# A selective scan's product in SBUF instead of PSUM, beside a stream of gathers

## The chip, the cores and the metric

The kernel runs on 1 core of one Trainium2 chip. The metric is the device time of one execution in microseconds (us); lower is better. Engines are named as in the profile: PE (TensorE, with PEld its weight loads), DVE (VectorE), ACT (ScalarE), POOL (GpSimd) and SP (SyncE, which issues DMAs). Each engine runs its own instructions in order; semaphores order them against each other.

## The reference

Four residual blocks follow each other on an image pair `x` of shape (2, 32, 64, 64), float32: `x = x + block(groupnorm(x))`. The first is a normalisation with bicubic maps, the second an aggregation over 3x3 neighbours with a small feed-forward net. The third and the fourth matter here.

Block three is a selective scan over each image's 4096 pixels as tokens, with 64 inner channels d and 16 states n:

```
dt, Bm, Cm = split(u @ W_xproj.T)          # u: (b, L, 64); Bm, Cm: (b, L, 16)
delta = softplus(dt @ W_dt.T + b_dt);  A = -exp(A_log)
h = exp(delta * A) * h + (delta * u) * Bm  # per token, state (64, 16)
y = sum over n of h * Cm
y = (y + u * D) * silu(z);  out = y @ W_out.T
```

Block four is a deformable 3x3 convolution: a plain convolution gives 9 offset pairs and 9 masks per pixel; the image is sampled bilinearly at the 9 places, weighted, and multiplied by a 32 x 288 matrix.

## The kernel before, in words

Blocks one and two run on both images at once, and so does the layer norm of block three. Then the images are staggered: image 0's scan comes first, and its deformable convolution runs beside image 1's scan.

**The scan.** The 16 states are 8 pairs (`PAIRS`); a pair's two states with 64 channels fill 128 partitions. The tokens come in 4 chunks of 1024 (`CHUNK`). Names in the code: `dl` is delta, `du` = delta * u, `dA` = exp(delta * A) (two slots, j % 2), `hs` the states of a chunk, `carry` the last column of each pair, `dBC` (two slots) the product h * C. `du`, `dA`, `hs` and `dBC` all lie in the SBUF tensor `scratch`, and the trace names them so. PE copies a row of B or C to 64 partitions with a selector matrix (`broadcast`, L969), into PSUM banks 0 and 1 for B and 2 and 3 for C. `add_states` (L984) sums `dBC` over the pair's two states and all pairs into banks 4 and 5, `start_y` (L977) puts u * D there first.

For image 1, `scan_vector` gives DVE everything but exp: `du` (L1020) once a chunk, then for each pair j the product with B (L1024), the scan over the tokens (L1027), the copy of the last column (L1029), and the product with C (L1032); at a chunk's end `gate` (L1016) multiplies y with silu(z). ACT computes `dA` (L1008), `scan_tensor` is PE's side. For image 0, the functions `helped_...` do the same work with another split: ACT copies B to SBUF (L1059), POOL makes the product with `du` (L1071), and DVE's scan is L1085. The change leaves these alone.

**The gathers.** For block four, an image's samples are rows of 4 corners by 32 channels of a `corner_table` in DRAM, built by `prepare`. A group is 128 pixels, so an image has 32 groups, numbered 0 to 31 for image 0 and 32 to 63 for image 1. `group_gather` (L733) issues 9 indirect DMAs a group from POOL, one for each tap, 576 in all; their row numbers come from an SBUF tensor (`idx_all`, for later groups `idx_slot`). `got` has 5 slots, so POOL may be 5 groups ahead of `group_weigh` on DVE: a copy of the next row numbers (L741, behind the wait for the group's 9 gathers), the product with the weights (L744), and three additions (L748, L751, L754). `group_transpose` (L761) and `group_multiply` (L777, L779) are PE's part, `group_copy` and `group_out` ACT's.

**The order around the change.** It is written by hand. In image 1's scan, `between` sets five groups a chunk into all three engines' programs, at the pairs j in `TURN_AFTER = (0, 2, 3, 5, 7)`: on DVE behind the pair, on PE and ACT within it. So groups 4 to 23 are weighed in this stage, and the other groups of image 0 stand in `project` before it and in `prepare` behind it. Between two groups DVE runs pairs 1 and 2, pair 3, pairs 4 and 5, pairs 6 and 7, and then the gate, `du` and pair 0. The semaphores of the change count up: `b_psum` and `c_psum` (a broadcast is there), `b_used` (the product with B is made), `h_done` (the scan is done), `hc_done` (the product with C is made), `y_done` (`add_states` is done). `tell` signals an instruction's end and makes DVE itself wait for it.

Of the kernel before, what the change touches and what calls it, by code (L numbers as in the profile page):

```python
# [15 lines left out]
ALU = mybir.AluOpType  # L16
# [11 lines left out]
PAIRS = DS // 2  # L28
# [56 lines left out]
def build(nc, x, mats, vecs, wts, bic, anchors, base, sel, out):  # L85
    ctx = ExitStack()
    with ctx:
        def sb(name, shape, dt=F32):
            return ctx.enter_context(nc.sbuf_tensor(name, shape, dt))

        def sem(name):
            return ctx.enter_context(nc.semaphore(name))
# [18 lines left out]
        def banks(first, n, rows=slice(0, P)):  # L111

            return PS[rows, first:first + n, :].rearrange("p b n -> p (b n)")

        def tell(engine, ins, signal, n=1):

            ins.then_inc(signal, 1)
            engine.wait_ge(signal, n)
# [553 lines left out]
        def chunk_buffer(k, n=1):  # L672
            return scratch[:, k * CHUNK:(k + n) * CHUNK]

        dl = XN[:, 0, :]
        du = chunk_buffer(0)

        def resid(c):
            return chunk_buffer(2 + c % 2)

        hs = chunk_buffer(3)
        dA = chunk_buffer(4, 2).rearrange("p (s n) -> p s n", s=2)
        dBC = chunk_buffer(6, 2).rearrange("p (s n) -> p s n", s=2)
        parts = sb("parts", [96, L], BF16)
        prime = sb("prime", [P, 16])
        carry = sb("carry", [P, PAIRS])
# [3 lines left out]
        sc = {n: sem("scan_" + n) for n in ("b_psum", "c_psum", "b_used", "exp_done", "h_done", "hc_done", "y_done", "y_used",  # L690
                                            "dbu_done", "du_done",
                                            "o_psum")}
# [269 lines left out]
        def broadcast(pe, i, j, which, first, waited):  # L962


            i, j = i + j // PAIRS, j % PAIRS
            if waited:
                pe.wait_ge(*waited)
            for n in range(2):
                last = nc.tensor.matmul(PS[:, first + n, :], selb[:, which, j, :],  # L969
                                        parts[:, bass.ds(i * CHUNK + n * BANK, BANK)], start=True, stop=True)  # L970
            last.then_inc(sc["c_psum" if which else "b_psum"], 1)

        def start_y(pe, i, c):

            pe.wait_ge(sc["y_used"], c + 1)
            for n in range(2):
                nc.tensor.matmul(PS[:, 4 + n, :], diagD[:, :], u[:, bass.ds(i * CHUNK + n * BANK, BANK)],  # L977
                                 start=True, stop=False)

        def add_states(pe, c, j):  # L980

            pe.wait_ge(sc["hc_done"], c * PAIRS + (j + 2))
            for n in range(2):
                last = nc.tensor.matmul(PS[:, 4 + n, :], wt[:, W_SUM:W_SUM + P], dBC[:, j % 2, n * BANK:(n + 1) * BANK],  # L984
                                        start=False, stop=(j == PAIRS - 1))
            last.then_inc(sc["y_done"], 1)

        def scan_tensor(pe, i, c, between=nothing, ends=False):

            for j in range(PAIRS):  # L990
                s = c * PAIRS + j
                if j in TURN_AFTER:
                    between(TURN_AFTER.index(j))
                broadcast(pe, i, j, 1, 2, (sc["hc_done"], s + 1))
                if j:
                    add_states(pe, c, j - 1)
                else:
                    start_y(pe, i, c)
                if not ends or j + 1 < PAIRS:
                    broadcast(pe, i, j + 1, 0, 0, (sc["h_done"], s + 3))  # L1000
            add_states(pe, c, PAIRS - 1)

        def scan_scalar(act, i, c, between=nothing):
# [9 lines left out]
        def gate(v, tok, c):  # L1013

            v.wait_ge(sc["y_done"], c * PAIRS + (PAIRS + 2))
            nc.vector.tensor_tensor(zy[:, tok], banks(4, 2), zy[:, tok], ALU.mult).then_inc(sc["y_used"], 1)  # L1016

        def scan_vector(v, i, c, between=nothing):
            tok = bass.ds(i * CHUNK, CHUNK)
            vchain(v, nc.vector.tensor_tensor(du, dl[:, tok], u[:, tok], ALU.mult))  # L1020
            for j in range(PAIRS):
                s = c * PAIRS + j
                v.wait_ge(sc["b_psum"], s + 1)
                tell(v, nc.vector.tensor_tensor(banks(0, 2), du, banks(0, 2), ALU.mult), sc["b_used"], s + 2)  # L1024
                v.wait_ge(sc["exp_done"], s + 1)
                v.wait_ge(sc["hc_done"], s + 1)
                tell(v, nc.vector.tensor_tensor_scan(hs, dA[:, j % 2, :], banks(0, 2), carry[:, j:j + 1], ALU.mult, ALU.add),  # L1027
                     sc["h_done"], s + 3)
                nc.vector.tensor_copy(carry[:, j:j + 1], hs[:, CHUNK - 1:CHUNK])  # L1029
                v.wait_ge(sc["c_psum"], s + 1)  # L1030
                v.wait_ge(sc["y_done"], s + 1)
                nc.vector.tensor_tensor(dBC[:, j % 2, :], hs, banks(2, 2), ALU.mult).then_inc(sc["hc_done"], 1)  # L1032
                if j in TURN_AFTER:
                    between(TURN_AFTER.index(j))
            gate(v, tok, c)
# [226 lines left out]
        with nc.Block() as block:  # L1262
# [35 lines left out]
            @block.tensor  # L1298
            def _(pe):
                project_tensor(pe, 0)  # L1300
                pe.wait_ge(pr["parts_ready"], 1)
                broadcast(pe, 0, 0, 0, 0, (pr["r_read"], 3))
                pe.wait_ge(pr["parts_ready"], 4)
                broadcast(pe, 0, 1, 0, 0, (sc["b_used"], 2))
                broadcast(pe, 0, 0, 1, 2, None)
                with nc.tensor.Fori(0, NCHUNK - 1) as i:
                    helped_tensor(pe, i)
                helped_tensor(pe, NCHUNK - 1, ends=True)
                output_tensor(pe, 0)
                prep[0][1](pe)  # L1310
                project_tensor(pe, 1, lambda k: tensor_turn(pe, k))
                pe.wait_ge(pr["parts_ready"], 8)
                broadcast(pe, 0, 0, 0, 0, (sc["b_used"], NCHUNK * PAIRS + 1))
                with nc.tensor.Fori(0, NCHUNK - 1) as i:
                    scan_tensor(pe, i, i + NCHUNK, lambda k: tensor_turn_in_loop(
                        pe, 0, i * TURNS + (IN_SCAN + k), i * TURNS + (IN_SCAN + k)))
                scan_tensor(pe, NCHUNK - 1, 2 * NCHUNK - 1, lambda k: tensor_turn(pe, IN_PREPARE - TURNS + k), ends=True)
                output_tensor(pe, 1)
                prep[1][1](pe, lambda k: tensor_turn(pe, IN_PREPARE + k))
                for G in range(IN_PREPARE + 3, REST):  # L1320
                    tensor_turn(pe, G)
                pe.wait_ge(l3["resid_in"], 32 * B)
                with nc.tensor.Fori(0, (B * GROUPS - REST) // SLOTS) as i:
                    for k in range(SLOTS):
                        tensor_turn_in_loop(pe, 1, i * SLOTS + (REST + k), i * SLOTS + (REST - GROUPS + k))
                for G in range(B * GROUPS, B * GROUPS + 2):
                    tensor_turn(pe, G)
# [22 lines left out]
            def _(v):  # L1350
# [19 lines left out]
                with nc.vector.Fori(0, NCHUNK) as i:  # L1370
                    vchain.enter(i, 1)

                    def turn(k):
                        G = i * TURNS + (IN_SCAN + k)
                        group_weigh(v, G, (IN_SCAN + k) % SLOTS, i + (IN_SCAN + k) // SLOTS)

                    scan_vector(v, i, i + NCHUNK, turn)
# [157 lines left out]
```

## Time and profile before

| what | value |
|---|---|
| median of 3 runs | 1226.37 us (1224.44 to 1229.01) |
| profiled execution | 1224.44 us, its span 1222.6 us |
| busy, share of the span | DVE 59%, POOL 58%, PE 50%, ACT 22% |
| image 0's scan | about 234 to 412 us |
| first gather of image 0, of image 1 | 454.0 us, 842.56 us |
| image 1's scan | about 512 to 752 us |

The span runs from the first to the last instruction. Busy time counts what an engine's instructions lasted, not what it waited. A gather's duration in the rows is the time that POOL spends on issuing it; the DMA itself lands later, 2.5 us behind the issue in the median. "Issue" as a releaser is time in which the engine waited for nothing that the profile shows. A line like "x4" merges instructions of one kind, and its second number is then the time from the first's start to the last's end.

### The profile page before, as it was taken

Reading aid. Unit: us, or ns where it says so; the run is one execution under the profiler, and the core shown is the slowest. Engines: PE = TensorE matmul, PEld = TensorE weight load, DVE = VectorE, ACT = ScalarE, POOL = GpSimd, SP = SyncE. Lnnn points to the kernel's source line nnn. Section 1 sums busy time; section 2 is a strip of 40 time slices with the busy share of each in tenths; the row PEclk is TensorE's granted clock in tenths of the full one; section 3 lists DMA queues with packets and bytes.
Section 4 is the critical chain, followed back from the end, with each engine's and each line's share of the span. In section 5 each row is a group of like instructions: output and inputs, shape, how many; then the busy total and the mean of one; then the engine's idle time right before and its main releaser. Section 6 shows DMA issues by size and latency. Waiting matters only on the chain.

```text
span 1222.6 us, 7461 instructions
## 1 busy us (share of the span) xinstructions
PE 614.4 (50%) x1884; PEld 293.1 (24%) x1884; DVE 726.2 (59%) x894; ACT 268.3 (22%) x357; POOL 708.6 (58%) x627
## 2 busy tenths in 40 slices
PE   3333676666776577457575865543323323323323
PEld 1121222222222123223232432222212212212212
DVE  4989733798998756789898988561221221221221
ACT  1110043844343136413131311110000000000000
POOL 0227000154355117877777777777777777777774
PEclk9656887788878779788787778855555555555555
DMA  3000006000000061111111112732111111111121
GB/s 101 0 0 0 1 26 137 1 0 0 0 0 1 14 137 50 41 52 47 49 48 50 50 51 59 171 77 56 51 51 52 52 51 52 49 52 52 52 67 36
DMA packets 21877, 56.13 MB, mean 46 GB/s; under 512 B 10176, under 2 KB 10432, under 8 KB 20608
## 3 DMA queue, kind: packets, MB, share of 16 engines
q0 software_dynamic: 18432, 37.79, 11.6%
q1 hardware_dynamic: 2992, 16.76, 6.2%
q10 hardware_dynamic: 432, 1.33, 0.4%
q8 instruction: 9, 0.15, 0.0%
q14 instruction: 12, 0.10, 0.0%
HBM read 42.21 MB, written 5.24 MB: 39 GB/s over the span
## 4 chain that ended last, share of the span: by engine, by line
POOL 49%; issue 18%; DVE 11%; PE 4%; DMA 2%; ACT 2%; POOLq 0%; DVEq 0%; ACTq 0%; SPq 0%
POOL got L733 47%; DVE scratch L1085 7%; POOL got L1071 1%; DVE scratch L1090 1%; POOL scratch L1071 1%; DMA corner_table<-scratch 1%; PE PS L841 1%; PE PS L842 1%; PE PS L850 1%; PE PS L984 1%; DMA XN<-ln_g 1%; PE PS L1162 0%; PE PS L609 0%; PE PS L860 0%; PE PS L1107 0%
## 5 line engine op out<-in xcount | busy, mean ns | idle before, releaser
L733 POOL DMA_INDIRECT got<-corner_table,idx_slot x486 | 486.4, 1001 | 148.1 <-issue 148.1
L741 DVE COPY idx_slot<-idx_all 128x9 uint32 (+1 forms) x64 | 11.1, 174 | 339.1 <-DMA got<-corner_table,idx_slot 282.1
L761 PE MATMUL PS<-mat,colg 128*128 128x128 f32 x256 | 63.9, 397 | 282.2 <-DVE colg L754 279.5
L984 PE MATMUL PS<-scratch,wt 128*128 128x512 f32 x256 | 146.7, 702 | 53.0 <-DVE scratch L1090 50.5
L733 POOL DMA_INDIRECT got<-corner_table,idx_all x90 | 95.5, 1062 | 75.7 <-DMA corner_table<-scratch 48.6
L1071 POOL TENSOR_TENSOR scratch<-scratch 128x1024 f32<-128x1024 f32 x16 | 41.8, 2613 | 160.3 <-ACT scratch L1059 136.4
L969 PE MATMUL PS<-parts,selb 96*128 (+1 forms) x256 | 87.0, 448 | 87.2 <-DVE scratch L1027 70.7
L777 PE MATMUL PS<-colT,wt 128*32 128x128 f32 x512 | 109.9, 387 | 27.9 <-ACT colT L767 27.9
L761 PEld LDWEIGHTS PS<-mat,colg 128*128 128x128 f32 x256 | 41.3, 199 | 307.9 <-DVE colg L754 297.8
L767 ACT ACTIVATE colT<-PS 128x512 f32<-128x512 f32 x64 | 38.2, 596 | 311.2 <-PE PS L761 311.2
L777 PEld LDWEIGHTS PS<-colT,wt 128*32 128x32 f32 x512 | 72.9, 154 | 70.5 <-ACT colT L767 36.6
L744 DVE TENSOR_TENSOR prodg<-got,coef 128x1152 f32<-128x1152 f32 x64 | 86.7, 1355 | 0.5
L984 PEld LDWEIGHTS PS<-scratch,wt 128*128 128x128 f32 x256 | 54.2, 222 | 114.7 <-DVE scratch L1090 66.1
L1027 DVE TENSOR_TENSOR_SCAN scratch<-scratch,carry,PS 128x1024 f32<-128x1024 f32 x32 | 75.1, 2347 | 1.1
L1071 POOL TENSOR_TENSOR got<-scratch 128x1024 f32<-128x1024 f32 x16 | 44.3, 2768 | 36.8 <-ACT scratch L1059 29.8
L969 PEld LDWEIGHTS PS<-parts,selb 96*128 96x128 bf16 x256 | 25.4, 109 | 155.6 <-DVE scratch L1027 88.4
L1085 DVE TENSOR_TENSOR_SCAN scratch<-scratch,carry 128x1024 f32<-128x1024 f32 x16 | 53.3, 3334 | 8.0 <-POOL scratch L1071 6.9
L1085 DVE TENSOR_TENSOR_SCAN scratch<-scratch,carry,got 128x1024 f32<-128x1024 f32 x16 | 48.6, 3035 | 6.3 <-POOL got L1071 5.1
L1059 ACT ACTIVATE scratch<-PS 128x1024 f32<-128x1024 f32 x32 | 32.7, 1023 | 78.2 <-PE PS L969 68.9
L786 ACT ACTIVATE G<-PS 32x128 f32 (+1 forms) x32 | 8.4, 264 | 180.8 <-PE PS L779 180.8
L538 PE MATMUL PS<-prod,mat 128*128 128x512 f32 x48 | 25.6, 698 | 34.4 <-DVE prod L300 24.5
L751 DVE TENSOR_TENSOR colg<-prodg 128x384 f32<-128x384 f32 x64 | 35.7, 558 | 8.6 <-PE PS L761 6.4
(304 smaller groups left out, 1000.7 us busy)
## 6 DMA issues: line engine op xcount, KB each, us to landing
got<-corner_table,idx_slot POOLq DMA_INDIRECT x486, 2.5
XN<-ln_g SPq DMA_DIRECT2D x8, 256.0 KB, 5.1
corner_table<-scratch SPq DMA_DIRECT2D x1, 2048.0 KB, 11.9
corner_table<-XN SPq DMA_DIRECT2D x1, 2048.0 KB, 12.2
G<-XN SPq DMA_DIRECT2D x6, 256.0 KB, 4.8
UZ<-scratch SPq DMA_DIRECT2D x6, 256.0 KB, 5.0
got<-corner_table,idx_all POOLq DMA_INDIRECT x90, 2.5
X<-in_x SPq DMA_DIRECT2D x4, 256.0 KB, 5.8
```

Of the source, the lines that this page charges most:

```text
L733: pool.indirect_dma_start(got[:, slot, tap, :, :].rearrange("p k c -> p (k c)"), None, tables[b], bass.IndirectOffsetOnAxis(ap=index[:, ta ...
L744: tell(v, nc.vector.tensor_tensor(prodg[:, :, :, :].rearrange("p t k c -> p (t k) c"), got[:, slot, :, :, :].rearrange("p t k c -> p (t k) ...
L751: nc.vector.tensor_tensor(colg[:, 0:3 * P].rearrange("p (t k c) -> p t (k c)", k=2, c=C), prodg[:, 0:6, 0:2, :].rearrange("p t k c -> p t ...
L761: last = nc.tensor.transpose(PS[:, 6, r * P:r * P + P], colg[:, r * P:r * P + P], ident)
L767: nc.scalar.activation(colT[:, :], PS[:, 6, :], ACT.Copy).then_inc(l3["t_read"], 1)
L777: nc.tensor.matmul(PS[0:C, 7, 0:P], wt[:, W_L3 + C * r:W_L3 + C * r + C], colT[:, r * P:r * P + P], start=(r == 0), stop=False)
L969: last = nc.tensor.matmul(PS[:, first + n, :], selb[:, which, j, :], parts[:, bass.ds(i * CHUNK + n * BANK, BANK)], start=True, stop=True)
L984: last = nc.tensor.matmul(PS[:, 4 + n, :], wt[:, W_SUM:W_SUM + P], dBC[:, j % 2, n * BANK:(n + 1) * BANK], start=False, stop=(j == PAIRS - 1))
L1027: tell(v, nc.vector.tensor_tensor_scan(hs, dA[:, j % 2, :], banks(0, 2), carry[:, j:j + 1], ALU.mult, ALU.add), sc["h_done"], s + 3)
L1059: nc.scalar.activation(Bs[j % 2], banks(0, 2), ACT.Copy).then_inc(sc["b_used"], 1)
L1071: nc.gpsimd.tensor_tensor(dBu[j % 2], du, Bs[j % 2], ALU.mult).then_inc(sc["dbu_done"], 1)
L1085: tell(v, nc.vector.tensor_tensor_scan(hs, dA[:, j % 2, :], dBu[j % 2], carry[:, j:j + 1], ALU.mult, ALU.add), sc["h_done"], s + 3)
```

## The change

`scan_vector`: the product du * B is written into the `dBC` slot of the pair in SBUF and no longer over B's PSUM banks; the scan reads it there; the product with C then overwrites the same slot. The wait for `y_done`, which says that the slot's last content has been summed, moves from the second product up to the first. `scan_tensor`: the broadcast of B for pair j + 1 waits for the product with B of pair j and no longer for its scan, and it stands ahead of `add_states` (or `start_y`) rather than behind.

```diff
@@ scan_tensor @@
                 broadcast(pe, i, j, 1, 2, (sc["hc_done"], s + 1))
+                if not ends or j + 1 < PAIRS:
+                    broadcast(pe, i, j + 1, 0, 0, (sc["b_used"], s + 2))
                 if j:
                     add_states(pe, c, j - 1)
                 else:
                     start_y(pe, i, c)
-                if not ends or j + 1 < PAIRS:
-                    broadcast(pe, i, j + 1, 0, 0, (sc["h_done"], s + 3))
@@ scan_vector @@
+                slot = dBC[:, j % 2, :]
                 v.wait_ge(sc["b_psum"], s + 1)
-                tell(v, nc.vector.tensor_tensor(banks(0, 2), du, banks(0, 2), ALU.mult), sc["b_used"], s + 2)
+                v.wait_ge(sc["y_done"], s + 1)
+                tell(v, nc.vector.tensor_tensor(slot, du, banks(0, 2), ALU.mult), sc["b_used"], s + 2)
                 v.wait_ge(sc["exp_done"], s + 1)
                 v.wait_ge(sc["hc_done"], s + 1)
-                tell(v, nc.vector.tensor_tensor_scan(hs, dA[:, j % 2, :], banks(0, 2), carry[:, j:j + 1], ALU.mult, ALU.add),
+                tell(v, nc.vector.tensor_tensor_scan(hs, dA[:, j % 2, :], slot, carry[:, j:j + 1], ALU.mult, ALU.add),
                      sc["h_done"], s + 3)
                 nc.vector.tensor_copy(carry[:, j:j + 1], hs[:, CHUNK - 1:CHUNK])
                 v.wait_ge(sc["c_psum"], s + 1)
-                v.wait_ge(sc["y_done"], s + 1)
-                nc.vector.tensor_tensor(dBC[:, j % 2, :], hs, banks(2, 2), ALU.mult).then_inc(sc["hc_done"], 1)
+                nc.vector.tensor_tensor(slot, hs, banks(2, 2), ALU.mult).then_inc(sc["hc_done"], 1)
```

On DVE, one pair within a chunk of image 1's scan, behind a group's last addition (L754). Before (an instruction SCALAR_TENSOR_TENSOR at L1027 is the scan; PS is PSUM, scratch is SBUF):

```order
L754 TENSOR_TENSOR colg<-prodg 128x96
L1024 TENSOR_TENSOR PS<-scratch,PS 128x1024 [waits scan_b_psum]
L1027 SCALAR_TENSOR_TENSOR scratch<-scratch,carry,PS 128x1024 [waits scan_hc_done,scan_exp_done,scan_b_used]
L118 REGISTER_ALU
L1029 COPY carry<-scratch 128x1 [waits scan_h_done]
L1032 TENSOR_TENSOR scratch<-scratch,PS 128x1024 [waits scan_y_done,scan_c_psum]
```

And the same place now:

```order
L754 TENSOR_TENSOR colg<-prodg 128x96
L1026 TENSOR_TENSOR scratch<-scratch,PS 128x1024 [waits scan_y_done,scan_b_psum]
L1029 SCALAR_TENSOR_TENSOR scratch<-scratch,carry 128x1024 [waits scan_hc_done,scan_exp_done,scan_b_used]
L118 REGISTER_ALU
L1031 COPY carry<-scratch 128x1 [waits scan_h_done]
L1033 TENSOR_TENSOR scratch<-scratch,PS 128x1024 [waits scan_c_psum]
```

PSUM is gone from the scan's operands and from the first product's output, and the wait for `scan_y_done` stands two instructions with data earlier. In the text the lines keep their numbers of before.

On PE, pair 1 of a chunk, between the start of y and the next group's part. Before:

```order
L977 MATMUL PS<-UZ,diagD 128x512
L967 REGISTER_ALU
L969 MATMUL PS<-parts,selb 128x512 [waits scan_h_done]
L969 MATMUL PS<-parts,selb 128x512
L967 REGISTER_ALU
L969 MATMUL PS<-parts,selb 128x512 [waits scan_hc_done]
L969 MATMUL PS<-parts,selb 128x512
L984 MATMUL PS<-scratch,wt 128x512 [waits scan_hc_done]
L984 MATMUL PS<-scratch,wt 128x512
L967 REGISTER_ALU
L969 MATMUL PS<-parts,selb 128x512 [waits scan_h_done]
L969 MATMUL PS<-parts,selb 128x512
```

And now:

```order
L977 MATMUL PS<-UZ,diagD 128x512
L969 MATMUL PS<-parts,selb 128x512 [waits scan_hc_done]
L969 MATMUL PS<-parts,selb 128x512
L967 REGISTER_ALU
L969 MATMUL PS<-parts,selb 128x512 [waits scan_b_used]
L969 MATMUL PS<-parts,selb 128x512
L984 MATMUL PS<-scratch,wt 128x512 [waits scan_hc_done]
L984 MATMUL PS<-scratch,wt 128x512
```

The broadcast of B (that which waited for `scan_h_done`) has moved ahead of the sum (L984) and waits for `scan_b_used`; the broadcast of B for pair 1 has moved ahead of L977, out of this piece.

## Rows read from the trace of the kernel before

**Rows 1.** The page: span, busy time by engine, and the chain that ended last.

```profile
span 1222.6 us, 7461 instructions
...
PE 614.4 (50%) x1884; PEld 293.1 (24%) x1884; DVE 726.2 (59%) x894; ACT 268.3 (22%) x357; POOL 708.6 (58%) x627
...
POOL 49%; issue 18%; DVE 11%; PE 4%; DMA 2%; ACT 2%; POOLq 0%; DVEq 0%; ACTq 0%; SPq 0%
```

**Rows 2.** The waits of POOL from 440 us to the end: us, times, longest.

```profile
POOL got L733 <- issue: 175.2, 575, 0.3
POOL got L733 <- DMA corner_table<-scratch: 48.6, 1, 48.6
```

**Rows 3.** Busy time by stretch: engine us (instructions), TensorE clock, DMA share, GB/s.

```profile
514.00:748.00 234.00, 154.77 (x531) 75.20 (x529) 207.41 (x229) 54.71 (x73) 180.06 (x178) 0.81 0.19 50
```

**Rows 4.** The waits of DVE and PE from 512 to 750 us.

```profile
DVE idx_slot L741 <- DMA got<-corner_table,idx_slot: 18.5, 6, 4.1
...
DVE scratch L1032 <- PE PS L969: 0.8, 3, 0.3
```

**Rows 5.** Timeline of DVE, 568 to 592 us: start us, us, instruction.

```profile
568.52 1.35 DVE L744 TENSOR_TENSOR prodg<-got,coef 128x1152 f32<-128x1152 f32 x1
...
572.08 1.22 DVE L1020 TENSOR_TENSOR scratch<-XN,UZ 128x1024 f32 x1
...
574.70 2.35 DVE L1027 TENSOR_TENSOR_SCAN scratch<-scratch,carry,PS 128x1024 f32<-128x1024 f32 x1
...
580.93 0.17 DVE L741 COPY idx_slot<-idx_all 128x9 uint32 x1 [2.55 <-DMA got<-corner_table,idx_slot]
581.15 1.36 DVE L744 TENSOR_TENSOR prodg<-got,coef 128x1152 f32<-128x1152 f32 x1
...
584.84 2.35 DVE L1027 TENSOR_TENSOR_SCAN scratch<-scratch,carry,PS 128x1024 f32<-128x1024 f32 x1
...
589.69 2.35 DVE L1027 TENSOR_TENSOR_SCAN scratch<-scratch,carry,PS 128x1024 f32<-128x1024 f32 x1
```

**Rows 6.** Timeline of POOL over the same stretch, the gathers of L733.

```profile
568.77 1.92 POOL L733 DMA_INDIRECT got<-corner_table,idx_slot  x1 [0.30 <-issue]
...
572.25 1.87 POOL L733 DMA_INDIRECT got<-corner_table,idx_slot  x1 [0.30 <-issue]
...
581.91 1.41 POOL L733 DMA_INDIRECT got<-corner_table,idx_slot  x1 [0.30 <-issue]
...
584.87 0.94 POOL L733 DMA_INDIRECT got<-corner_table,idx_slot  x1 [0.30 <-issue]
...
605.81 1.18 POOL L733 DMA_INDIRECT got<-corner_table,idx_slot  x1 [0.30 <-issue]
```

**Rows 7.** Timeline of POOL, 498 us, and of DVE beside it.

```profile
498.10 5.90 POOL L733 DMA_INDIRECT got<-corner_table,idx_all  x1 [0.30 <-issue]
...
498.57 4.61 DVE L828 TENSOR_TENSOR XN<-XN,scratch 128x1024 f32<-128x1024 f32 x4
```

**Rows 8.** Image 0, two-input scans (L1085) and POOL multiplies (L1071) that overlap.

```profile
333.55 3.21 DVE L1085 TENSOR_TENSOR_SCAN scratch<-scratch,carry,got 128x1024 f32<-128x1024 f32 x1
...
338.23 2.35 DVE L1085 TENSOR_TENSOR_SCAN scratch<-scratch,carry 128x1024 f32<-128x1024 f32 x1
...
332.26 2.36 POOL L1071 TENSOR_TENSOR scratch<-scratch 128x1024 f32<-128x1024 f32 x1 [2.29 <-DVE scratch L1085]
338.83 3.90 POOL L1071 TENSOR_TENSOR got<-scratch 128x1024 f32<-128x1024 f32 x1 [4.21 <-ACT scratch L1059]
```

**Rows 9.** Timeline of PE in the scan of image 1.

```profile
596.42 0.60 PE L969 MATMUL PS<-parts,selb 96*128 x2
596.86 1.88 PE L984 MATMUL PS<-scratch,wt 128*128 128x512 f32 x4
```

**Rows 10.** The queue of SP: the second corner table; POOL: its first gather.

```profile
781.51 0.48 SPq L1149 DMA_DIRECT2D corner_table<-XN  x1
...
842.56 0.94 POOL L733 DMA_INDIRECT got<-corner_table,idx_all  x1 [0.30 <-issue]
```

## The prediction, on record before the changed kernel ran

> **What bounds the kernel now.** I began with the page. DVE has the most busy time, but the chain that ended last is POOL's: its gathers and the fixed gap between them ("issue") make up two thirds of the span [rows 1]. A chain says who ended last, not that it never paused, so the next view was POOL's waits. From 440 us on it waits once for another engine or queue, 48.6 us for the first corner table; the 175.2 us that remain are 575 gaps of 0.30 us between 576 gathers [rows 2]. So from the first table to the end POOL is never held up by DVE, PE or a queue. The end of the kernel is the start of the gathers plus 576 gathers and their gaps, plus a short tail.
>
> The changed lines run in the scan of image 1, 514 to 748 us. There DVE is busy for 207.41 of 234 us and has all but filled its time [rows 3], but its few waits are for gathered rows: 18.5 us in 6 waits, against 0.8 us for a broadcast from PE [rows 4]. DVE follows POOL. What the change does to DVE's own speed is therefore worth nothing unless it makes DVE slower than POOL; what it does to POOL's gathers goes to the end one for one.
>
> Next come the gathers themselves. Most take 0.94 us, some much longer, so POOL does depend on something. Beside the DVE timeline the long ones have one explanation: a gather that begins while DVE runs an instruction with two inputs in SBUF ends 0.82 us after that instruction does. The gather at 568.77 ends at 570.69, and L744 (got and coef) ended at 569.87; the gather at 572.25 ends at 574.12, and L1020 (dl and u) ended at 573.30; the one at 581.91 ends at 583.32, and L744 ended at 582.51 [rows 5, 6]. The longest, 5.90 us, lies over four additions L828 that end at 503.18, and it ends at 504.00 [rows 7]. The scan of today reads dA from SBUF and its second operand from PSUM, and the gather that began 0.03 us behind its start took the plain 0.94 us [rows 5, 6].
>
> **The change, part by part.**
>
> *Where the product goes.* L1024 wrote du times B over B's PSUM banks; now it writes dBC's slot in SBUF. One input is still PSUM, so it holds nothing that a gather wants. I cost it at its present 1.22 us; the output's place could make it a tenth longer or shorter, 0.12 us on each of 32, and DVE's wait for gathers covers it.
>
> *What the scan reads.* All 32 scans now have both inputs in SBUF. The scan's length itself should not move: in image 0 the scans of this form take 2.35 us when POOL is not in the way [rows 8], as L1027's do [rows 5]. But those rows also show what the form costs a neighbour. The POOL multiply that begins at 338.83, inside the scan of 338.23 to 340.58, takes 3.90 us where one alone takes 2.36; the scan at 333.55, begun inside the multiply of 332.26 to 334.62, takes 3.21 us [rows 8]. A scan with two SBUF inputs and a POOL instruction exclude each other, as L744 and a gather do. So I take each of the 32 scans to hold up the gather that begins in it until the scan's end.
>
> The price of one scan has bounds: gathers begin 0.94 + 0.30 = 1.25 us apart, so the first to begin in a scan of 2.35 us does so 0 to 1.25 us behind its start, and loses 2.35 to 1.10 us. Over 32 scans that is 35 to 75 us. Which value it is follows from the phase, and the phase is fixed by DVE's wait in L741, from which everything after is counted. (With POOL slowed, DVE should wait before each of the 20 groups, not 6 times.) Counted from a waited L741 at 580.93:
> - L744 ends at +1.58, and the gather caught in it at +2.40; the next ones begin at +2.70 and +3.95 [rows 5, 6].
> - The first scan begins at +3.91 and would end at +6.26 [rows 5]. The gather at +3.95 (584.87 in the trace, 0.03 us behind the scan) is caught and ends at 6.26 + 0.82 = +7.08 where +4.89 was its end: 2.2 us.
> - From there the next gathers begin 1.12 and 2.37 us behind the scan's end. A second scan begins 4.85 us behind the first (589.69 - 584.84), 2.50 us behind its end, and so just misses the gather at 2.37 and catches that at 3.62, which then ends at 2.50 + 2.35 + 0.82 = 5.67 in place of 4.56: 1.1 us.
> - At the chunk's turn L1020 stands 3.78 and the scan 6.40 us behind L741 [rows 5]. L1020 catches the gather of +3.95 until +5.0 (0.94 us), and the scan that of +7.38 until +8.75 (1.26 us): 2.2 us.
>
> A chunk has five groups; between two groups lie two scans three times, one once, and one with the turn once. So there are 16 first scans at 2.2 = 35.2, 12 second scans at 1.1 = 13.2, 4 turns at 2.2 = 8.8. L744 itself lengthens a gather by 0.47 us where DVE waited 1.8 us for its landing (1.41 against 0.94) and by 0.24 us in another such group (1.18) [rows 6]: 20 x 0.35 = 7.0. Together 64 us. Today's stage has such losses as well: POOL is busy for 180.06 us with 178 gathers, of which 178 x 0.944 = 168.0 is the plain work, so 12.0 us are lost [rows 3], and L744 often catches a gather at the full (1.92 us) [rows 6]. Net: 64.2 - 12.0 = +52 us.
>
> By the Trainium skill, page "SBUF — State Buffer", section "Who interferes with whom", a VectorE instruction with two SBUF inputs contends with a GpSimd instruction that reads SBUF, and this agrees with the multiplies of rows 8. The same section infers that a tensor_tensor does not stall a DMA's descriptor generation, because that needs the write side; by that inference the change costs nothing and the time stays near 1225 us. This trace disagrees for L744, L1020 and L828 [rows 5 to 7]; I give the inference what chance is left for the scan.
>
> *The moved wait and the moved broadcast.* The slot must be free before the product is written, so the wait on y_done now stands ahead of L1024 rather than ahead of the second product. Behind it on DVE stand the scan, the copy and the product, and PE and ACT wait for those. It asks for the sum of pair j-2. On PE that sum now stands behind the broadcast of B for pair j, which waits for the product of pair j-1. From that product's end PE needs 0.60 us for the broadcast and 1.88 for the sum [rows 9], some 2.5; DVE needs 3.6 us for scan and second product. 1.1 us of room at this rate; at half the rate the sum ends some 1.4 us late. Then DVE is late by that, which its wait for gathers (2.5 us a group and more) hides, though the second scan moves in phase. The broadcast in turn no longer waits for the scan: at best the 0.8 us of rows 4. Zero for both, the phase left to the range.
>
> *Behind the stage.* Turn for turn DVE stays tied to the same groups, so preparation and POOL shift alike. The second table's transfer was issued at 781.51, and its first gather ran at 842.56 [rows 10]; the 61 us between hold the transfer and room, both ends move alike, and no new wait appears.
>
> Sum: the profiled execution took 1224.44 us (span 1222.6 and 1.8 around it), the lowest of three; +52 gives 1276.4. The median of the three is 1226.37, 1.9 above it; part of that may be in the new runs too, so 1277.
>
> **The rivals.**
> *The scan leaves gathers alone.* It takes 2.3 ns an element against 1.2 of a product, so it might leave every other turn of the port to others, and a gather's short access may slip in where a whole multiply can't. Against it: rows 8, where neither slips in. POOL is then as before, and DVE's order costs nothing: 1225 us, not slower than before. It decides from the first scan: if the gather in it is 0.94 us long, all +52 are gone.
> *First scans miss.* The margin is 0.04 us. If a changed start on DVE or one more semaphore wait moves the scan behind the gather's start, it catches only the next one: 2.2 - 1.25 = 0.95 us each, 16 x 1.25 = 20 us less: 1257.
> *Second scans catch early.* The margin is 0.13 us the other way; a product made late by PE moves the scan by up to 1.4 us. Then 12 x 1.25 = 15 us more: 1292.
> *The early broadcast helps.* If DVE, not POOL, bounded the stage, taking B's broadcast out of the path would gain up to 0.8 us here, and the scans before the stage are untouched. Rows 2 speak against it, and nothing in it reaches 6 us.
>
> **Numbers.** Forecast 69%, first scans miss 9%, second scans catch 10%, scans leave gathers alone 11% (mostly no change), a real gain 1%. 1277 is the likeliest case. The forecast's own range is 1263 to 1287. The range to state takes in both phase rivals, 1246 to 1294, and leaves the no-change case outside. A change within 0.5%, 6 us, can't be told from none here. Faster by more 0.02, same 0.10, slower 0.88.
>
> **What would show it.** Right: gathers in the scan of image 1 of 2.5 to 3.2 us, each ending 0.82 us behind a scan's end; POOL's busy time in that stage up by some 50 us with the same 0.30 us gaps; DVE waiting for gathers in nearly each group; scans still 2.35 us; image 1's own gathers as before. Wrong: gathers of 0.94 us inside scans (the first rival); scans of 3 us and more, POOL holding DVE; a DVE wait for PE at the first product of more than 2 us a group; or a wait of POOL for the second table.

## The result, and the profile after

| | before | changed kernel |
|---|---|---|
| median | 1227.58 us (1224.44 to 1229.01, 4 runs) | 1259.39 us (1253.15 to 1263.19, 4 runs) |
| ratio, over all 27 executions of the changed kernel | | 1.0263, 95% interval 1.0243 to 1.0283 |
| forecast | | 1277 us, range 1246 to 1294 |

The kernel became 31.8 us slower. The forecast had +50 on the median; direction and range held, but the forecast change was more than half again too large (50 against 31.8). The time is close to that of the rival called "first scans miss" (1257 us), which had been given 9%; it came about in another way than that rival had described, as told below.

The execution that was profiled first had a span of 1329.2 us, far above all timed runs: behind 820 us PE issued about one instruction in 0.7 us for long stretches. The same kernel, profiled again in the fourth experiment, had a span of 1258.1 us and none of that, so the stalls are put down to that execution and not to the kernel. All rows of the changed kernel below are from this second profile. First its page and its waits; the columns are those of [rows 1, 2 and 4], with DVE's waits taken from 512 to 790 us.

```profile
span 1258.1 us, 7458 instructions
...
PE 615.2 (49%) x1884; PEld 288.2 (23%) x1884; DVE 728.2 (58%) x894; ACT 268.9 (21%) x357; POOL 742.5 (59%) x627
...
POOL 51%; issue 17%; DVE 11%; PE 4%; DMA 2%; ACT 2%; POOLq 0%; DVEq 0%; ACTq 0%; SPq 0%
...
POOL got L733 <- issue: 175.2, 575, 0.3
POOL got L733 <- DMA corner_table<-scratch: 48.6, 1, 48.6
...
DVE idx_slot L741 <- DMA got<-corner_table,idx_slot: 42.9, 17, 5.0
DVE scratch L1026 <- PE PS L984: 7.3, 12, 0.9
```

DVE's work is what it was (728.2 against 726.2 us). POOL's busy time went from 708.6 to 742.5 us, +33.9, while its waits did not move at all: the same 575 gaps, the same single wait for the table. The gathers themselves got longer. DVE now waits 42.9 us for gathered rows, 17 times where it waited 6 times, so it is further from being the bound than before. In its stage the loss reads like this (the row to set beside [rows 3]):

```profile
514.00:782.00 268.00, 162.63 (x536) 74.78 (x534) 210.82 (x230) 55.93 (x74) 214.06 (x178) 0.78 0.16 43
```

The stage is 34 us longer for the same 178 gathers: 214.06 where they took 180.06 us, exactly 34.0 more. One pair of scans shows how. DVE, then POOL, then PE, all from the second chunk (L1026 is the product with B, L1029 the scan, L1033 the product with C):

```profile
618.17 1.36 DVE L744 TENSOR_TENSOR prodg<-got,coef 128x1152 f32<-128x1152 f32 x1
...
621.84 2.37 DVE L1029 TENSOR_TENSOR_SCAN scratch<-scratch,carry 128x1024 f32<-128x1024 f32 x1
...
624.32 1.21 DVE L1033 TENSOR_TENSOR scratch<-scratch,PS 128x1024 f32<-128x1024 f32 x1
626.42 1.22 DVE L1026 TENSOR_TENSOR scratch<-scratch,PS 128x1024 f32<-128x1024 f32 x1 [0.89 <-PE PS L984]
627.68 2.35 DVE L1029 TENSOR_TENSOR_SCAN scratch<-scratch,carry 128x1024 f32<-128x1024 f32 x1
...
619.12 1.22 POOL L733 DMA_INDIRECT got<-corner_table,idx_slot  x1 [0.30 <-issue]
620.64 0.94 POOL L733 DMA_INDIRECT got<-corner_table,idx_slot  x1 [0.30 <-issue]
621.89 0.94 POOL L733 DMA_INDIRECT got<-corner_table,idx_slot  x1 [0.30 <-issue]
623.14 1.84 POOL L733 DMA_INDIRECT got<-corner_table,idx_slot  x1 [0.30 <-issue]
...
627.78 3.01 POOL L733 DMA_INDIRECT got<-corner_table,idx_slot  x1 [0.30 <-issue]
...
621.87 1.03 PE L969 MATMUL PS<-parts,selb 96*128 x2 [8.06 <-DVE scratch L1026]
622.69 3.62 PE L984 MATMUL PS<-scratch,wt 128*128 128x512 f32 x4
```

Read the first scan, 621.84 to 624.21. The gather that begins 0.05 us behind its start takes the plain 0.94 us: it escapes. The next, at 623.14, is held and ends at 624.98, 0.77 us behind the scan's end; it lost 0.90 us. The second scan should have begun 4.85 us behind the first. It began 5.84 us behind, mostly because DVE waited 0.89 us for PE's sum (L984), and so a gather began 0.10 us behind its start, was held and took 3.01 us, and lost 2.07 us.

The sum was late because PE ran at its lower clock. PE had been idle for 8.06 us before the broadcast at 621.87, and the broadcast and the sum behind it took 1.03 and 3.62 us. In the stretch of [rows 9] they took 0.60 and 1.88 us. The column before the last two is the granted clock, first of the changed kernel, then of the kernel before:

```profile
621.80:626.40 4.60, 4.53 (x7) 1.64 (x8) 3.66 (x4) 0.00 (x0) 3.72 (x3) 0.50 0.17 43
```

```profile
596.40:599.00 2.60, 2.34 (x8) 0.87 (x6) 2.56 (x2) 1.64 (x2) 1.99 (x3) 1.00 0.21 57
```

0.50 is the 1.2 GHz level, 1.00 the 2.4 GHz level.

### The profile page after: what moved, and what is told of

Its sections match the earlier page's. It is cut to its first block, busy times and chain, and to the rows that moved or that the text cites. A ratio compares the mean times of both kernels' runs of the same rounds, so it can differ in the third digit from the quotient of the medians.

```text
span 1329.2 us, 7458 instructions
## 1 busy us (share of the span) xinstructions
PE 611.3 (46%) x1884; PEld 282.5 (21%) x1884; DVE 726.1 (55%) x894; ACT 269.3 (20%) x357; POOL 747.4 (56%) x627
## 4 chain that ended last, share of the span: by engine, by line
another core or an unknown queue 25%; POOL 21%; issue 14%; DVE 13%; PE 9%; ACT 3%; DMA 2%; ACTq 0%; POOLq 0%; DVEq 0%; SPq 0%
POOL got L733 19%; DVE scratch L1086 6%; PE PS L777 3%; PE PS L761 2%; ACT colT L767 1%; POOL got L1072 1%; DVE scratch L1091 1%; POOL scratch L1072 1%; DMA corner_table<-scratch 1%; PE PS L779 1%; PE PS L1108 1%; PE PS L984 1%; PE PS L841 1%; PE PS L842 1%
## 5 line engine op out<-in xcount | busy, mean ns | idle before, releaser
L733 POOL DMA_INDIRECT got<-corner_table,idx_slot x486 | 523.6, 1077 | 188.4 <-issue 146.6
L777 PE MATMUL PS<-colT,wt 128*32 128x128 f32 x512 | 95.4, 345 | 349.8 <-issue 208.6
L984 PE MATMUL PS<-scratch,wt 128*128 128x512 f32 x256 | 161.9, 766 | 52.5 <-DVE scratch L1091 49.2
L777 PEld LDWEIGHTS PS<-colT,wt 128*32 128x32 f32 x512 | 64.4, 137 | 396.5 <-issue 307.2
L733 POOL DMA_INDIRECT got<-corner_table,idx_all x90 | 98.8, 1097 | 75.7 <-DMA corner_table<-scratch 48.5
L744 DVE TENSOR_TENSOR prodg<-got,coef 128x1152 f32<-128x1152 f32 x64 | 86.8, 1357 | 1.6
L984 PEld LDWEIGHTS PS<-scratch,wt 128*128 128x128 f32 x256 | 59.1, 241 | 122.1 <-DVE scratch L1091 64.5
L761 PE MATMUL PS<-mat,colg 128*128 128x128 f32 x256 | 56.9, 358 | 50.4 <-DVE colg L754 33.4
L1029 DVE TENSOR_TENSOR_SCAN scratch<-scratch,carry 128x1024 f32<-128x1024 f32 x32 | 75.8, 2368 | 1.1
L786 ACT ACTIVATE UZ<-PS 32x128 f32 (+1 forms) x32 | 8.6, 267 | 256.9 <-remote 198.8
L1086 DVE TENSOR_TENSOR_SCAN scratch<-scratch,carry 128x1024 f32<-128x1024 f32 x16 | 53.4, 3335 | 8.0 <-POOL scratch L1072 7.0
L761 PEld LDWEIGHTS PS<-mat,colg 128*128 128x128 f32 x256 | 36.1, 177 | 71.3 <-DVE colg L754 37.1
```

Of the source, the lines that this page charges most:

```text
L733: pool.indirect_dma_start(got[:, slot, tap, :, :].rearrange("p k c -> p (k c)"), None, tables[b], bass.IndirectOffsetOnAxis(ap=index[:, ta ...
L744: tell(v, nc.vector.tensor_tensor(prodg[:, :, :, :].rearrange("p t k c -> p (t k) c"), got[:, slot, :, :, :].rearrange("p t k c -> p (t k) ...
L761: last = nc.tensor.transpose(PS[:, 6, r * P:r * P + P], colg[:, r * P:r * P + P], ident)
L777: nc.tensor.matmul(PS[0:C, 7, 0:P], wt[:, W_L3 + C * r:W_L3 + C * r + C], colT[:, r * P:r * P + P], start=(r == 0), stop=False)
L1029: tell(v, nc.vector.tensor_tensor_scan(hs, dA[:, j % 2, :], slot, carry[:, j:j + 1], ALU.mult, ALU.add), sc["h_done"], s + 3)
L1086: tell(v, nc.vector.tensor_tensor_scan(hs, dA[:, j % 2, :], dBu[j % 2], carry[:, j:j + 1], ALU.mult, ALU.add), sc["h_done"], s + 3)
```

## The experiments

Ratios are to runs of the kernel before on the same chip, of which the first four share one set (median 1227.36 us) and e5 to e7, e8 and e9, and e10 one each.

### e1 to e4: which part has the price

**e1**, the kernel before, but the scan reads an SBUF tensor:

```diff
-tensor_tensor_scan(hs, dA[:, j % 2, :], banks(0, 2), carry[:, j:j + 1], ...)
+tensor_tensor_scan(hs, dA[:, j % 2, :], du, carry[:, j:j + 1], ...)
```

> The kernel before with one edit: image 1's scan takes du, which lies in SBUF, as its second operand in place of the product in PSUM (so its states lack the factor B). The product is still made into PSUM, and the waits and PE's order stand as before. Theory H (a scan with two SBUF inputs holds up the gather that begins in it, and nothing else of the change matters): first scans 0.9 us, second scans 1.1 us (4.85 us apart as before), turns 2.2 us, less today's loss: 1227.5 + 28 to 33, so 1254 to 1261 us. Rival W (the price is in the write into SBUF or the moved wait): 1227 us, no change. Rival O (the price is PE's new order): 1227 us as well.

Measured: 1254.04 us (1253.75 to 1255.76), ratio 1.0207, 1.0184 to 1.0230. So +26.7 us with nothing changed but the scan's second operand. Rivals W and O, which had 1227 us here, can't explain this: the product's place, the waits and PE's order are those of before. Its timeline, DVE and POOL, at one pair of scans:

```profile
526.85 2.37 DVE L1027 TENSOR_TENSOR_SCAN scratch<-scratch,carry 128x1024 f32<-128x1024 f32 x1
...
531.72 2.35 DVE L1027 TENSOR_TENSOR_SCAN scratch<-scratch,carry 128x1024 f32<-128x1024 f32 x1
...
526.89 0.94 POOL L733 DMA_INDIRECT got<-corner_table,idx_slot  x1 [0.30 <-issue]
528.14 1.83 POOL L733 DMA_INDIRECT got<-corner_table,idx_slot  x1 [0.30 <-issue]
...
532.77 2.06 POOL L733 DMA_INDIRECT got<-corner_table,idx_slot  x1 [0.30 <-issue]
```

The first scan costs 0.89 us, the second, 4.87 us behind it, 1.12 us: its gather begins 1.05 us behind its start.

**e2**, the other half: the product goes to the SBUF slot and its wait moves up, the scan still reads PSUM.

```diff
-tell(v, nc.vector.tensor_tensor(banks(0, 2), du, banks(0, 2), ALU.mult), sc["b_used"], s + 2)
+v.wait_ge(sc["y_done"], s + 1)
+tell(v, nc.vector.tensor_tensor(dBC[:, j % 2, :], du, banks(0, 2), ALU.mult), sc["b_used"], s + 2)
 ...
-v.wait_ge(sc["y_done"], s + 1)                     # ahead of the product with C
```

> The kernel before with the product written into the SBUF slot and the wait for y_done moved up to it, while the scan still reads B's PSUM banks (so its states lack the factor du) and PE's order is that of before. Theory H: the scan has one SBUF input, so no gather is held: 1227 us, within 0.5%. Rival W (write or moved wait costs): 1250 us or more.

Measured: 1226.59 us (1224.19 to 1230.39, 10 runs), ratio 0.9993, 0.9975 to 1.0011: no change. In its trace no gather is held in any of the 32 scans. Rival W is out: neither the write into SBUF nor the moved wait costs anything while PE keeps its order.

**e3**, the changed kernel with PE's order and wait of before (the broadcast of B behind the sum, waiting for `h_done`):

> The changed kernel with PE's order of before: the sum stands ahead of the broadcast of B, which waits for the scan. Theory H with its second part L (in the changed kernel the moved wait lets PE's sum make the second product 0.3 to 0.9 us late, and so the second scan catches a gather earlier, 1.35 to 1.9 us in place of 1.1): here the sum is early, the second scan begins 4.85 us behind the first and costs 1.1 us, 12 x 0.3 to 0.8 = 4 to 9 us less than the changed kernel: 1250 to 1256 us. If L is wrong: 1259 us as the changed kernel. Rival O (PE's order is the whole price): 1227 us.

Measured: 1255.14 us (1253.35 to 1255.95), ratio 1.0207, 1.0184 to 1.0230, as e1. DVE, then POOL:

```profile
621.03 2.38 DVE L1029 TENSOR_TENSOR_SCAN scratch<-scratch,carry 128x1024 f32<-128x1024 f32 x1
...
625.88 2.35 DVE L1029 TENSOR_TENSOR_SCAN scratch<-scratch,carry 128x1024 f32<-128x1024 f32 x1
...
621.08 0.94 POOL L733 DMA_INDIRECT got<-corner_table,idx_slot  x1 [0.30 <-issue]
622.33 1.84 POOL L733 DMA_INDIRECT got<-corner_table,idx_slot  x1 [0.30 <-issue]
...
626.97 2.02 POOL L733 DMA_INDIRECT got<-corner_table,idx_slot  x1 [0.31 <-issue]
```

The same first scan as in the changed kernel, but the second begins 4.85 us behind it, and its gather loses 1.1 us and not 2.07.

**e4**, the changed kernel again:

> The changed kernel once more, beside the others on one chip and for a second profile: 1259 us (1253 to 1263), a span within 5 us of the timed runs', and in the scan of image 1 the same pattern as in its first profile: the first scan behind a group begins about 0.06 us ahead of a gather and doesn't catch it (0.9 us at the next one), the second scan costs 1.3 to 1.9 us. If the late stalls of the first profile (PE issuing one instruction in 0.7 us behind 820 us) belong to the kernel, the span is again above 1300 us.

Measured: 1258.84 us (1257.3 to 1259.91), ratio 1.0238, 1.0214 to 1.0261, and the rows shown above. Against e3 PE's new order costs 3.7 us by the medians, though it lets a broadcast go earlier. The four times of e3 all lie below the four of e4, but the two intervals overlap and the changed kernel's own times scatter over 10 us, so the size of this part rests on the traces. The traces add up what the scans hold, each long gather against 0.944 us:

| gathers held in | forecast | e4, changed | e3, old PE order | e1 |
|---|---|---|---|---|
| 16 first scans | 35.2 | 14.1 | 14.1 | 14.1 |
| 12 second scans | 13.2 | 19.0 | 13.0 | 13.4 |
| 4 turns, L1020 and scan | 8.8 | 7.9 | 7.9 | 7.7 |
| L744 | 7.0 | 6.5 | 6.4 | 6.7 |
| sum | 64.0 | 47.5 | 41.4 | 41.9 |

The kernel before loses 13.2 us in the same 180 gathers (about four fifths of it by L744, the rest by L1020), so e4 has +34 and e1 and e3 +28. Measured were +31.5, +26.7 and +27.8 us. In the stalled first profile of the changed kernel the first scans cost 14.1 us and the second scans 19.4, much as in e4.

### e5, e6 and e10: is it the phase?

The first scans came out at 0.88 us each, not at the 2.2 of the forecast. If that is a matter of the phase, of where a gather's start falls within a scan to a few hundredths of a microsecond, then delays on an engine that waits anyway must move the time up and down. All three runs are e3's kernel (1255.1 us) with memsets of unused PSUM on DVE ahead of the product with B, in the 16 first pairs:

```diff
+if j in (1, 3, 4, 6):
+    nc.vector.memset(PS[64:P, 7, 0:440], 0.0)      # e5; e6: two of 500 columns; e10: 500 and 375
 v.wait_ge(sc["b_psum"], s + 1)
 v.wait_ge(sc["y_done"], s + 1)
```

> The changed kernel with PE's order of before, and on DVE a memset of an unused part of PSUM (440 columns, by the rate of other memsets 0.4 to 0.5 us) ahead of the product with B in the 16 pairs that come first behind a group (j = 1, 3, 4, 6). Without it this kernel takes 1255.1 us, and the gathers lie 0.05 and 1.30 us behind such a scan's start; the first isn't caught, the second loses 0.88 us. Theory P (the loss is set by when a gather starts within the scan: 2.18 us less that distance, and nothing within 0.09 us of the scan's start): the scan P us later meets the gather 1.30 - P behind its start, which loses 0.88 + P; with P = 0.45 that is 1.33 us each and 16 x 0.45 = 7 us more: 1262 us. Rival C (each such scan costs what it costs, wherever it stands, since DVE waits for gathers anyway): 1255 us.

> As the kernel before it, with two memsets of 500 columns (together 0.9 to 1.1 us). Theory P: the loss of a first scan is 0.88 + 1.0 = 1.9 us, 16 x 1.0 = 16 us more than 1255.1: 1269 to 1273 us, each long gather about 2.8 us. This is nearly the full 2.2 us that the forecast put on these scans. If the shift passes 1.2 us the first gather escapes again and the time falls back to 1256. Rival C: 1255 us.

> As e6, with the second memset cut from 500 to 375 columns, so the 16 first scans begin about 0.11 us sooner than in e6, where the gathers lay 0.03 and 1.28 us behind them and the first escaped. Theory P: the first gather now lies some 0.14 us behind the scan's start, past the 0.09 us within which gathers escaped so far, and is held for 2.0 us in place of 0.88: 16 x 1.15 = 18 us more than e6, 1268 to 1273 us, though DVE does less. Rival C (the pads' sum or DVE's load matters, not the phase): 1253 us as e6 or a little less.

| | gathers behind a first scan's start | lost in 16 | median (range) | ratio (interval) |
|---|---|---|---|---|
| e3 | 0.05, 1.30 us | 14.1 us | 1255.14 (1253.35 to 1255.95) | 1.0207 (1.0184 to 1.0230) |
| e5 | 0.80 us | 21.8 us | 1259.82 (1259.63 to 1261.44) | 1.0282 (1.0266 to 1.0297) |
| e6 | 0.03, 1.28 us | 14.1 us | 1252.82 (1249.85 to 1253.83) | 1.0216 (1.0198 to 1.0234) |
| e10 | 0.16 us | 32.0 us | 1269.73 (1268.89 to 1273.0) | 1.0364 (1.0344 to 1.0384) |

e5 came out 2 us below the 1262 that had been worked out; in the traces its first scans lose 7.7 us more than e3's, where 7 had been expected. e3 is compared with the others by its ratio, as its runs of the kernel before are another set; by the ratios e3 and e6 can't be told apart.

e6 first, DVE then POOL, and behind it e10:

```profile
527.93 2.35 DVE L1032 TENSOR_TENSOR_SCAN scratch<-scratch,carry 128x1024 f32<-128x1024 f32 x1
...
527.96 0.94 POOL L733 DMA_INDIRECT got<-corner_table,idx_slot  x1 [0.30 <-issue]
529.21 1.83 POOL L733 DMA_INDIRECT got<-corner_table,idx_slot  x1 [0.30 <-issue]
```

```profile
527.39 2.35 DVE L1032 TENSOR_TENSOR_SCAN scratch<-scratch,carry 128x1024 f32<-128x1024 f32 x1
...
527.55 2.95 POOL L733 DMA_INDIRECT got<-corner_table,idx_slot  x1 [0.30 <-issue]
```

e6 was expected at 1269 to 1273 unless the shift passed 1.2 us; it did (two memsets of 0.47 us, and a gap of 0.16 or 0.17 ahead of each), the first gather escaped again, and the time fell below e5's although DVE does more. e10 takes 0.13 us of delay out of e6 and is 16.9 us slower: 18 had been worked out, 16 x 1.15. Rival C, for which only the number of scans counts, is out. e10 is also what the forecast had described: first scans that catch the first gather, 2.0 us each. With second scans like e3's (13.0 us) such a kernel takes 1270 us.

### e7 to e9: can a delay make the kernel before faster?

The kernel before holds gathers too, mostly with L744. In the last loop, groups 34 to 63, DVE is idle for 8.8 us a group, so the product may as well begin a microsecond later. The kernel before there, DVE then POOL:

```profile
924.33 0.17 DVE L741 COPY idx_slot<-idx_all 128x9 uint32 x1 [8.79 <-DMA got<-corner_table,idx_slot]
924.47 1.36 DVE L744 TENSOR_TENSOR prodg<-got,coef 128x1152 f32<-128x1152 f32 x1
...
925.49 1.16 POOL L733 DMA_INDIRECT got<-corner_table,idx_slot  x1 [0.30 <-issue]
```

```diff
 v.wait_ge(gathered[slot], uses * (16 * TAPS) + 16 * TAPS)
 v.nop(nofuse=True)
+nc.vector.memset(banks(0, 2)[:, 0:850], 0.0)       # e7; e8: banks(0, 3)[:, 0:1300]; the last loop alone
 nc.vector.tensor_copy(idx_slot[:, slot, :], ...)
```

> The kernel before (product in PSUM) with one edit: in the last loop, which weighs groups 34 to 63, a memset of 850 columns of unused PSUM (0.7 to 0.9 us) stands on DVE ahead of the copy of row numbers and the product L744. There DVE waits 8.9 us a group, and L744 begins 0.9 us ahead of the gather that it catches, which loses 0.2 to 0.4 us. Theory P: with the pad L744 begins about when a gather has just begun, so it catches only the next one near its own end: 0 to 0.1 us lost instead of 0.3, 30 groups, less 0.8 us at the very end of the kernel: 5 to 8 us faster, 1219 to 1222 us. If the pad is too short, L744 begins just ahead of the gather and loses up to 1.0 us each: up to 20 us slower. Rival C: 1228 us, 0.8 us slower for the tail alone.

Measured: 1246.17 us (1244.83 to 1246.9), ratio 1.0162, 1.0148 to 1.0176. The expectation of a gain failed, its clause on a pad that is too short came true: the memset took 0.77 us, the product (L746 here) began 0.25 us ahead of a gather, and that gather took 1.91 us.

```profile
943.60 1.34 DVE L746 TENSOR_TENSOR prodg<-got,coef 128x1152 f32<-128x1152 f32 x1
...
943.85 1.91 POOL L733 DMA_INDIRECT got<-corner_table,idx_slot  x1 [0.30 <-issue]
```

From group 34 on the gathers lose 25.7 us where they lost 8.6 before, and e8's 4.5; e7 and e8 differ by 21.2 us in these losses and by 23.4 us in their medians. **e8** takes 1300 columns:

> The kernel before with a memset of 1300 columns of unused PSUM (850 columns took 0.77 us, so some 1.17 us) ahead of L744 in the last loop, groups 34 to 63. In e7 the product began 0.25 us ahead of a gather and cost it 0.97 us; 0.4 us later it begins some 0.15 us behind that gather's start, which is then not held, and it ends about 0.3 us into the next one, which loses 0.05 to 0.2 us. Theory P: 30 groups x (0.30 lost before - 0.1) = 6 us less, 1.2 us more at the very end: 1219 to 1223 us, where the kernel before takes 1226 to 1227. If DVE's start scatters by more than the 0.15 us, some groups lose 1 us and the gain is gone: 1226 to 1235. Rival C: 1228.

Measured: 1222.75 us (1219.83 to 1225.51, 10 runs) against 1225.85, ratio 0.9969, 0.9960 to 0.9979: 3.1 us or 0.3% faster. Here the product begins 0.20 us behind a gather's start, and only the next loses 0.17 us:

```profile
928.96 1.34 DVE L746 TENSOR_TENSOR prodg<-got,coef 128x1152 f32<-128x1152 f32 x1
...
928.76 0.94 POOL L733 DMA_INDIRECT got<-corner_table,idx_slot  x1 [0.30 <-issue]
930.01 1.11 POOL L733 DMA_INDIRECT got<-corner_table,idx_slot  x1 [0.30 <-issue]
```

From group 34 on the gathers' losses fell from 8.6 to 4.5 us, and from the last gather to the span's end it took 12.5 us where it took 11.4, about as forecast: net 3.0 for this part of the traces. The two profiled executions as wholes don't show the gain (spans of 1223.7 and 1222.6 us): e8's had its first gather 2.6 us later and lost 1.3 us more before group 34. It stands on the medians of 10 and 17 runs.

**e9** adds a memset of 380 columns ahead of L744 in three of five groups a chunk of the scan, where DVE has less room.

> As e8, and in the scan of image 1 a memset of 380 columns of unused PSUM (0.36 us) ahead of L744 in three of five groups a chunk, those at pairs 2, 5 and 7, where L744 began 0.25 us ahead of a gather and held it for 0.97 us (9 of 12 groups in the trace of the kernel before). Theory P: it then begins 0.1 us behind that gather's start and holds none but the next for 0.1 us: 9 x 0.85 = 7 to 8 us less than e8, if DVE's later start (0.36 us in each of the three) does not shift a further scan or L1020 onto a gather; the product L1020 may escape as well, 4 x 0.9. So 1209 to 1216 us. If the later start makes DVE the bound in this stage (it has 18.5 us of waits for gathers, the pads take 12 x 0.4 = 5): 1219 to 1222.

Measured: 1222.99 us (1221.81 to 1226.73, 8 runs), ratio 0.9975, 0.9965 to 0.9986: no better than e8; the 7 to 8 us did not come. The losses in groups 4 to 23 went from 13.3 us in e8 to 14.9. In five groups of the twelve a gather that had begun 0.10 us behind the memset's start and 0.20 us ahead of the product was held to the product's end; gathers in the same place in e8 (the one at 928.76 above) were not:

```profile
560.75 0.38 DVE L742 MEMSET PS<- 64x380 f32 x1
...
561.05 1.34 DVE L746 TENSOR_TENSOR prodg<-got,coef 128x1152 f32<-128x1152 f32 x1
...
560.85 2.36 POOL L733 DMA_INDIRECT got<-corner_table,idx_slot  x1 [0.30 <-issue]
```

Something that DVE did between 560.85 and 561.05 held it, the memset, the copy of row numbers at 561.04, or both. In e8 gathers that began within its longer memset, one of them 0.12 us behind its start, took 0.94 us. Which it was stays open.

## Why the prediction was right in direction and more than half again too large

- **POOL bounds the kernel from 454 us on, and a longer gather goes to the end one for one:** right. POOL's waits are the same to 0.1 us, and 34.0 us more in the gathers of the stage stand beside 35.5 us between the two spans and 31.8 us between the medians.
- **A scan with two SBUF inputs holds up gathers, and nothing else of the edit has a price of that size:** right, and shown from both sides (e1 with the operand alone +26.7 us, e2 with the rest of DVE's edit 0).
- **The first scans catch the gather at 0.03 to 0.05 us behind their start, 2.2 us each:** wrong, and this is the step that failed. The place was right to 0.02 us (0.04 to 0.06 us in the trace), the rule was not: I took it as the condition that the gather begins while DVE's instruction runs, but the held gathers in the rows that I showed began 0.17 us or more behind an instruction's start [rows 5, 6], or 0.47 us ahead of a row of four [rows 7]. A gather up to 0.09 us behind a scan's start escapes. Measured 0.88 us each, 14.1 in place of 35.2 us. The rival "first scans miss" had the right price (0.95 us, 1257 us) by another mechanism: it needed the scan to begin behind the gather's start. That did not happen; the gather still began inside the scan and escaped all the same. That its time was met is in part luck, the more so as it left out the dearer second scans. With a margin of 0.04 us, against a rule not tested that close, an escape of the first gather should have had half the chances.
- **Second scans 1.1 us:** right where the second begins 4.85 us behind the first (e3, 13.0 us against 13.2). In the changed kernel they cost 19.0 us, by the next point.
- **The moved wait has no effect of its own:** wrong in the sum, though foreseen as a rival. The forecast's room of 1.1 us was reckoned from [rows 9], which PE ran at a granted clock of 1.00. Behind the 8.06 us of idleness shown above the clock was 0.50, and the broadcast took 1.03 and the sum 3.62 us: the case "at half the rate" that the forecast named, left out of its sum and priced at 15 us as the rival "second scans catch early". DVE waited for the sum 12 times, 0.6 us in the mean, once ahead of each second scan, and so the next gather began sooner behind the scan's start and was held for longer. DVE's wait itself is hidden, as said; the shift is worth 6.0 us in the traces, 3.7 by the medians (e3 against e4).
- **Turns, L744, scan's length:** right: 7.9 against 8.8, 6.5 against 7.0, and 2.35 to 2.42 us against 2.35.
- **Behind the stage nothing changes:** right, POOL did not wait for the second table.

The two misses were of opposite sign, 21 us too much and 6 us too little; the turns, L744 and the loss of the kernel before (13.2 us, not 12.0) make up the rest of the 18 us between the forecast's +52 and the +34 of the traces. The Trainium skill, page "SBUF — State Buffer", section "Who interferes with whom", infers that a tensor_tensor does not stall descriptor generation. The runs disagree for the scan, as the trace before did for L744, a tensor_tensor: the gathers in 32 scans lost nothing with one operand in PSUM, and 32 to 50 us with both in SBUF, by when the scan began. The same section's rule for two SBUF inputs agrees with e1 and e2.

## What to carry to other kernels

Before an operand of a VectorE instruction moves from PSUM to SBUF, ask whether the other one is in SBUF as well and what POOL is doing beside it: a change in which DVE's own work stayed the same cost 2.6% here, through an engine on which no line was changed. Where two engines are tied in phase, a delay on the one with time to spare can be worth more than its own length in either direction (0.13 us less of it, 16 times, cost 16.9 us), so compute the phase, and give a margin of hundredths of a microsecond no more than an even chance. A forecast should test its rule on rows as close to the edge as the case that it decides.

## What the runs showed of the hardware

- Gathers that began 0.11 to 1.34 us behind the start of a scan with two SBUF inputs were held, all of them; those that began 0.02 to 0.09 us behind took 0.94 us, and at 0.10 us both were seen. One that began 0.08 to 0.10 us behind and escaped made the scan itself 2.41 or 2.42 us long, where others took 2.35 to 2.38: then it is the scan that is held. In e4:

```profile
602.07 2.41 DVE L1029 TENSOR_TENSOR_SCAN scratch<-scratch,carry 128x1024 f32<-128x1024 f32 x1
...
602.15 0.94 POOL L733 DMA_INDIRECT got<-corner_table,idx_slot  x1 [0.30 <-issue]
```

- A held gather ends 0.76 us behind the scan's end, and 0.82 us behind a product's. Its loss falls in a line with the distance of its start from the scan's: 2.06 us at 0.10, 2.00 at 0.16, 1.36 at 0.80, 1.26 at 0.90, 1.09 at 1.08, 0.88 at 1.30.
- Scans that read one operand from PSUM held none of the gathers within them, in 32 scans before and in 32 of e2.
- A memset of PSUM took 0.42 us for 440 columns of 64 partitions, and for 128 partitions 0.77 us for 850 columns and 1.14 us for 1300.
